# Hidden values in pairs, weights loaded from two queues, rows transposed by a transfer, and a new order of work

## The chip, the core and the metric

The kernel runs on one core of one Trainium2 chip. The metric is the device time of one execution in microseconds (us). TensorE (PE) multiplies matrices, VectorE (DVE), ScalarE (ACT) and GpSimd (POOL) work element by element, and SyncE (SP) issues the transfers (DMAs). Before the change three executions took 2250.82, 2253.48 and 2256.40 us, the median is 2253.48 us.

## The reference, cut to what matters

For 16 batches of 512 rows and 512 columns: a layer norm, a cross attention with 16 heads over 120 context rows, a residual, a second layer norm, and a gated feed-forward net whose four operands are rounded to a 4-bit grid in blocks of 16 values.

```python
x = x + tanh(g_xattn[0]) * xattn(layernorm(x), ctx, ctx, fside, mask, wq, bq, wk, bk, wv, bv, wo, bo)
x = x + tanh(g_ffn[0]) * ffn(layernorm(x), w_gate, w_up, w_down)

def fp4_quant_dequant(x):              # blocks of 16 along the last dimension
    scale = max(max(abs(xb)) / 6, 1e-12)
    return GRID[searchsorted(MID, abs(xb / scale))] * sign(xb) * scale

gate = fp4_linear(x, w_gate)           # (rows, 512) -> (rows, 1408)
y = fp4_linear(x, w_up)
h = silu(gate) * y                     # 1408 hidden values to a row
return fp4_linear(h, w_down)           # quantises h too, 88 blocks of 16
```

In the attention `attn = softmax(q k^T / sqrt(32) + mask) * fside` is multiplied with `v`, and the result with `wo`.

## The kernel before, in words

The 8192 rows are 64 tiles of 128 rows; four tiles are a batch. Every product is made of three f16 products (high by high, high by low, low by high), so each operand stands in two f16 parts. The weights stay in SBUF. They are quantised and transposed in a prologue, in 16 jobs that are spread over four steps before tile 0 (`weights(0)` to `weights(3)` in each step, `job_of`).

The rest is a software pipeline. Each engine runs `step(T)` for T from -4 to 65, and in step T it works on several tiles at once: the norm of the rows of tile T+4 (`rows_in`, `rows_normal`, `rows_low`), the query projection and the scores of T+3, the softmax of T+2, the attention times values, the output projection, the residual (`middle`), the second norm and the quantising of the rows of T+1, gate and up (`f1(0)` to `f1(5)` on PE, `silu` on ACT, `mult` on DVE) of T, and the quantising of the hidden values and the down projection of T-1. `output` adds the down projection of T-2 to the residual. A step whose tile is the first of a batch (c = 0) also projects the keys, c = 2 the values, and c = 3 transposes the next batch's context.

The order of the pieces within a step is written out by hand at the end of each engine's `step`, with one list for the steps of the prologue (T < 0) and one for all others. Engines run in order and are held together by semaphores alone, so a piece that waits holds up everything behind it on its engine. On SP all transfers stand in one queue.

Names for what follows: `h` are a row's 1408 hidden values, `hsc` the 88 block scales, `hhl` the two f16 parts on the grid, `hT` (in the memory of `ha`) these parts transposed for the down projection. `quantise` (L294) makes them in six pieces: `hidden_scales` (L317 is the largest magnitude of each block), `h_values` (L323, L325), `h_row`, `h_rounding` (L337), `h_to_grid` (L341) and `h_products` (L346). In `h` value j of block b stands at j*88 + b, so L317 reads every block with a step of 88 words (352 bytes). `xn` are the rows after the first norm; PE transposes them (L1411) into the PSUM tile `ps_t`, and ACT (L797) and DVE (L1212) take the high and the low f16 part from there. `qs` and `ks` are the queries and keys laid out anew, by 12 transfers each (L498, L512). The quantised rows reach `xqT`, the probabilities `pT` and the hidden values `hT` through transposing transfers (L445, L462, L434).

Of the kernel before, what the change touches and what calls it, by code (L numbers as in the profile page):

```python
# [86 lines left out]
def program(nc, x, ctx, fside, mask, g_xattn, g_ffn, wq, wqb, wk, wkb, wv, wvb, wo, wob,  # L87
# [18 lines left out]
    with ExitStack() as stack:  # L106
# [43 lines left out]
        xn = sb("xn", [P, D])  # L150
        xTh, xTl = sb("xTh", [P, KT, P], F16), sb("xTl", [P, KT, P], F16)
# [8 lines left out]
        v32 = xn  # L160
# [18 lines left out]
        hsp = sb("hsp", [P, 2, HB], F16)  # L179
        hrow = sb("hrow", [P, 4])  # L180
# [26 lines left out]
        d_parts = (xh[:, 0:DB], xl[:, 0:DB])  # L207
# [54 lines left out]
        xt_pe, xt_hi, xt_lo = sem("xt_pe"), sem("xt_hi"), sem("xt_lo")  # L262
# [22 lines left out]
        XQ_N, HQ_N = 7, 10  # L285
# [8 lines left out]
        def quantise(ve, step, n, T, absolute, parted, src, amax_view, v, a, hilo, sc, sp, nb, row):  # L294
# [4 lines left out]
            amax, scale, inv = (sc[:, i, :] for i in range(3))  # L299
            k = [0]  # L300
# [8 lines left out]
            def over(s):  # L309
                return s.unsqueeze(1).to_broadcast([P, BLOCK, nb])  # L310

            v3, a3 = (y.rearrange("p (j b) -> p j b", j=BLOCK) for y in (v, a))
            both = hilo.rearrange("p s (j b) -> p s j b", j=BLOCK)
            grid3 = both[:, 1, :, :]

            def scales():
                done(nc.vector.tensor_reduce(amax, amax_view, AX.X, ALU.max, apply_absolute_value=True))  # L317
                after()
                done(nc.vector.tensor_scalar(scale, amax, 1.0 / 6.0, 1e-12, ALU.mult, ALU.max))

            def values():
# [3 lines left out]
                done(nc.vector.scalar_tensor_tensor(v3, src, TIE, over(inv), ALU.mult, ALU.mult))  # L325
# [17 lines left out]
            def products():  # L343
                after()
                ve.wait_ge(parted, T.at(PARTS, PARTS))
                done(nc.vector.tensor_tensor(both, grid3.unsqueeze(1).to_broadcast([P, 2, BLOCK, nb]),  # L346
                                             sp[:, :, :].unsqueeze(2).to_broadcast([P, 2, BLOCK, nb]), ALU.mult))
# [315 lines left out]
        def _(ac):  # L663
# [821 lines left out]
```

## Time and profile before

| | before |
|---|---|
| median of three executions | 2253.48 us |
| the profiled execution | 2251.02 us |
| its span | 2249.2 us (1.8 us of the time lie around it) |
| PE busy | 1999.8 us, 89% |
| DVE busy | 2077.5 us, 92% |
| ACT busy | 1279.4 us, 57% |
| POOL busy | 1389.9 us, 62% |
| DMA queue of SP | 49.0% of 16 engines' span |
| mean granted clock of PE | 0.973 |

Busy time is the union of an engine's instructions. PE's instructions overlap and their ends are modelled, so its share says only where it stands still. The kernel has three parts: the prologue until the hidden values of tile 0 are first reduced at 250.5 us, some 1850 us in which the pipeline is full, and a tail of some 147 us in which it empties. Two engines are nearly always busy, so which of the two ends a step has to be read step by step.

### The profile page before, as it was taken

Reading aid. Unit: us, or ns where it says so; the run is one execution under the profiler, and the core shown is the slowest. Engines: PE = TensorE matmul, PEld = TensorE weight load, DVE = VectorE, ACT = ScalarE, POOL = GpSimd, SP = SyncE. Lnnn points to the kernel's source line nnn. Section 1 sums busy time; section 2 is a strip of 40 time slices with the busy share of each in tenths; the row PEclk is TensorE's granted clock in tenths of the full one; section 3 lists DMA queues with packets and bytes.
Section 4 is the critical chain, followed back from the end, with each engine's and each line's share of the span. In section 5 each row is a group of like instructions: output and inputs, shape, how many; then the busy total and the mean of one; then the engine's idle time right before and its main releaser. Section 6 shows DMA issues by size and latency. Waiting matters only on the chain.

```text
span 2249.2 us, 47873 instructions
## 1 busy us (share of the span) xinstructions
PE 1999.8 (89%) x16200; PEld 1136.9 (51%) x16200; DVE 2077.5 (92%) x4858; ACT 1279.4 (57%) x3430; POOL 1389.9 (62%) x1505
## 2 busy tenths in 40 slices
PE   0245899999999999999999999999999999999995
PEld 0234555555555555555555555555555555555442
DVE  6988899999999999999999999999999999999984
ACT  2456656665566555665566656565656656566520
POOL 2333576676766667666766667666676666766621
PEclk9956999999999999999999999999999999999997
DMA  7012445555555545555555545556454555545531
GB/s 254 14 33 50 88 101 96 110 111 101 99 102 106 118 89 103 104 111 102 101 101 105 120 94 102 100 111 115 95 110 90 117 110 101 101 98 105 99 64 35
DMA packets 700933, 222.98 MB, mean 99 GB/s; under 512 B 676752, under 2 KB 676752, under 8 KB 700688
## 3 DMA queue, kind: packets, MB, share of 16 engines
q1 hardware_dynamic: 700688, 219.93, 49.0%
q8 instruction: 128, 2.10, 0.4%
q14 instruction: 117, 0.96, 0.1%
HBM read 41.95 MB, written 16.78 MB: 26 GB/s over the span
## 4 chain that ended last, share of the span: by engine, by line
PE 46%; DVE 21%; SPq 12%; issue 6%; DMA 5%; POOL 2%; ACT 1%; DVEq 0%; POOLq 0%; ACTq 0%
PE ps_d L1262 7%; PE ps_d L1264 7%; PE ps_d L1263 7%; SPq L498 6%; PE ps_f L1262 6%; PE ps_f L1263 6%; PE ps_f L1264 6%; DMA ha<-hhl 5%; SPq L512 5%; DVE hsc L317 4%; PE ps_s L1357 2%; DVE h L325 1%; DVE h L1068 1%; DVE hhl L346 1%; DVE xn L1107 1%
## 5 line engine op out<-in xcount | busy, mean ns | idle before, releaser
L1262 PE MATMUL ps_f<-WGU,xqT 128*128 128x512 f16 (+1 forms) x1536 | 557.2, 363 | 36.1 <-DVE h L1068 35.8
L1263 PE MATMUL ps_f<-WGU,xqT 128*128 128x512 f16 (+1 forms) x1536 | 556.0, 362 | 0.0
L1264 PE MATMUL ps_f<-WGU,xqT 128*128 128x512 f16 (+1 forms) x1536 | 555.9, 362 | 0.0
L737 ACT ACTIVATE sg<-ps_f,un 128x256 f32<-128x256 f32 (+1 forms) x384 | 174.5, 454 | 594.8 <-PE ps_f L1264 594.0
L595 POOL TENSOR_TENSOR se<-se,gp 128x480 f32<-128x480 f32 x256 | 353.7, 1382 | 212.5 <-ACT se L769 212.5
L769 ACT ACTIVATE se<-se,nmax 128x120 f32<-128x120 f32 x1024 | 389.9, 382 | 64.1 <-DVE nmax L1089 63.1
L599 POOL TENSOR_TENSOR se<-se,rden 128x480 f32<-128x480 f32 x256 | 253.6, 991 | 234.6 <-DVE rden L1119 224.3
L1262 PE MATMUL ps_d<-WD,ha 128*128 128x512 f16 x704 | 268.2, 381 | 33.7 <-DMA ha<-hhl 33.6
L1263 PE MATMUL ps_d<-WD,ha 128*128 128x512 f16 x704 | 267.4, 380 | 0.0
L1264 PE MATMUL ps_d<-WD,ha 128*128 128x512 f16 x704 | 267.3, 380 | 0.0
L1262 PEld LDWEIGHTS ps_f<-WGU,xqT 128*128 128x128 f16 x1536 | 150.2, 98 | 195.3 <-DVE h L1068 52.3
L619 POOL TENSOR_TENSOR xin<-xin,boB 128x512 f32<-128x512 f32 x64 | 160.9, 2514 | 134.2 <-DVE xn L1107 134.2
L1089 DVE CUSTOM_DVE_ANT_0 se<-ps_s,neg 128x120 f32<-128x120 f32 x1024 | 223.7, 277 | 16.1 <-PE ps_s L1357 15.1
L317 DVE TENSOR_REDUCE hsc<-h 128x88 f32<-128x1408 f32 x64 | 231.8, 3621 | 2.2
L1264 PEld LDWEIGHTS ps_f<-WGU,xqT 128*128 128x128 f16 x1536 | 150.5, 98 | 154.8 <-issue 1.4
L1263 PEld LDWEIGHTS ps_f<-WGU,xqT 128*128 128x128 f16 x1536 | 150.6, 98 | 136.3 <-issue 1.1
L769 ACT ACTIVATION_READ_ACCUMULATOR se<-se,nmax 128x1 f32 x1024 | 191.6, 187 | 0.0
L1068 DVE SCALAR_TENSOR_TENSOR h<-ps_f,un,sg 128x256 f32<-128x256 f32 (+1 forms) x384 | 174.1, 453 | 13.2 <-ACT sg L737 13.1
L1262 PE MATMUL ps_p<-xTh,Wq 128*128 128x128 f16 x1024 | 180.0, 222 | 0.8 <-DVE xTl L1212 0.8
L1263 PE MATMUL ps_p<-xTl,Wq 128*128 128x128 f16 x1024 | 179.9, 222 | 0.0
L1264 PE MATMUL ps_p<-xTh,Wq 128*128 128x128 f16 x1024 | 179.7, 222 | 0.0
L642 POOL TENSOR_TENSOR qlo<-p,qhi 128x512 f16<-128x512 f32 x64 | 150.4, 2350 | 12.9 <-ACT qhi L817 10.8
(177 smaller groups left out, 4588.0 us busy)
## 6 DMA issues: line engine op xcount, KB each, us to landing
xin<-in_x SPq DMA_DIRECT2D x64, 256.0 KB, 3.0
qs<-qhi SPq DMA_DIRECT2D x512, 32.0 KB, 1.9
out_rows<-x SPq DMA_DIRECT2D x64, 256.0 KB, 2.7
qs<-qlo SPq DMA_DIRECT2D x256, 32.0 KB, 1.9
cx<-in_ctx SPq DMA_DIRECT2D x16, 240.0 KB, 3.5
mraw<-in_mask_BxSxS_ik SPq DMA_DIRECT2D x64, 60.0 KB, 2.6
gp<-in_fside_BxSxS SPq DMA_DIRECT2D x64, 60.0 KB, 2.8
ks<-khi SPq DMA_DIRECT2D x128, 30.0 KB, 1.9
```

The costliest lines, as they stand in the source:

```text
L317: done(nc.vector.tensor_reduce(amax, amax_view, AX.X, ALU.max, apply_absolute_value=True))
L595: pool.tensor_tensor(e, e, gp[:, r, :].unsqueeze(1).to_broadcast([P, 4, SK]), ALU.mult)\
L599: pool.tensor_tensor(e, e, rden[:, r, 4 * u:4 * u + 4].unsqueeze(2) .to_broadcast([P, 4, SK]), ALU.mult).then_inc(pr_ok, 1)
L619: pool.tensor_tensor(xin[:, X.ring(4), :], xin[:, X.ring(4), :], boB[:, :], ALU.add)\
L642: pool.tensor_tensor(qlo[:, :, :], p32[:, :].rearrange("p (m r) -> p m r", r=P), qhi[:, :, :], ALU.subtract).then_inc(q_low, 1)
L737: act.activation(sg[:, c % 2, 0:w], ps_f[c % 2][:, 0:w], ACT.Silu, scale=un[:, 4:5])\
L769: last = act.activation(e, e, ACT.Exp, bias=nmax[:, r, i:i + 1], scale=-1.0, accum_out=den[:, r, i:i + 1])
L1068: vec.scalar_tensor_tensor(dst, ps_f[c % 2][:, w:2 * w].rearrange("p (j b) -> p j b", j=BLOCK), un[:, 5:6], sg[:, c % 2, 0:w].rearrange("p ...
L1089: last = vec.tensor_tensor_reduce(se[:, j * SK:(j + 1) * SK], ps_s[u % 2][:, i * SK:(i + 1) * SK], neg[:, r, :], -1.0, 3.4e38, ALU.add, AL ...
L1262: mm(out_, a[0], b[0], start=first, stop=False)
L1263: mm(out_, a[0], b[1], start=False, stop=False)
L1264: return mm(out_, a[1], b[0], start=False, stop=last)
```

## The change

- Pairs. The hidden values of a row are laid out as (j, b, e), j of 8, b of 88, e of 2: two values of one block stand side by side. The largest magnitude is taken over j and e. The scale's inverse is written out twice to the pair (`twice`, L334 of the changed kernel) and multiplied in a plain product (L337); POOL writes its scale parts twice. The weights are brought to the same order in the prologue: `down_halves` takes the place of one product by two, and ACT's copy (`pair_out`) reads its PSUM tile in another order. `hrow` gets two buffers.
- Two queues. In the prologue ACT issues the loads of `w_up`, the context and the small tensors; SP those of the projections, `w_down` and `w_gate`.
- The normalised rows. DVE writes them to PSUM (`ps_t`); ACT and DVE split them from there into `xp`, and a transposing transfer of SP (`rows_t`) makes `xT`. PE's four f32 transposes are gone. `v32` moves from the memory of `xn` to `ps_a`.
- `queries` on SP issues the eight transfers of `qhi` without waiting for the low part, and waits before the four of `qlo`.
- Order. All lists are new, and the steps behind the last tile (T of 64 and 65) have short lists of their own on SP and DVE.

```diff
+        xp = sb("xp", [P, 2, D], F16)
+        xT = sb("xT", [P, 2 * KT, P], F16)
+        xTh, xTl = xT[:, 0:KT, :], xT[:, KT:2 * KT, :]
...
-                done(nc.vector.tensor_reduce(amax, amax_view, AX.X, ALU.max, apply_absolute_value=True))
+                done(nc.vector.tensor_reduce(amax, amax_view, AX.X if run == 1 else AX.XY, ALU.max,
+                                             apply_absolute_value=True))
...
+                    done(nc.vector.tensor_scalar(twice.rearrange("p (b e) -> p b e", e=run),
+                                                 inv.unsqueeze(2).to_broadcast([P, nb, run]), TIE, None, ALU.mult))
+                    after()
+                    done(nc.vector.tensor_tensor(v3, v3, over(twice), ALU.mult))
...
+        def down_halves(r, y):
+
+            inv = d_inv[:, r * HB:(r + 1) * HB].unsqueeze(1).unsqueeze(3).to_broadcast([P, BLOCK // 4, HB, 2])
+            dst = y.rearrange("p (t j b e) -> p t j b e", t=2, j=BLOCK // 4, e=2)
+            src = wd32[:, r, :].rearrange("p (b t e j) -> p t j b e", t=2, j=BLOCK // 4, e=2)
+            return [(dst[:, t, :, :, :], src[:, t, :, :, :], inv) for t in range(2)]
...
             for c in range(NCH):
...
+                load_gu(sp, 0, w_gate, c)
...
+                def rows_t():
+                    X = T + 4
+                    if steps_of(X):
+                        sp.wait_ge(xt_lo, X.at(1, 1))
+                        hold()
+                        if (X + -1).begun():
+                            sp.wait_ge(qp_pe, (X + -1).at(1, 1))
+                            hold()
+                        sp.dma_start_transpose(xT[:, :, :], xp[:, :, :].rearrange("p s n -> p (s n)"))\
+                            .then_inc(xt_in, 16)
...
-                        for part, src in enumerate((qhi, qlo, qhi)):
+                        for part, src in ((0, qhi), (2, qhi), (1, qlo)):
+                            if part == 1:
+                                hold()
+                                sp.wait_ge(q_low, Q.at(1, 1))
...
-                if T.begun():
-                    loads(); side(); store(); keys(); queries(); hidden_t(); probs_t(0); probs_t(1)
+                if T.begun() and not steps_of(T):
+                    hidden_t(); store()
+                elif T.begun():
+                    loads(); keys(); store(); queries(); side(); hidden_t(); rows_t(); probs_t(0); probs_t(1)
                     quantised_t()
...
+            for c in range(NCH):
+                load_gu(ac, 1, w_up, c)
             ac.wait_ge(small_in, 96)
...
-                        act.activation(xTh[:, :, :], ps_t[:, :].rearrange("p (m r) -> p m r", r=P),
-                                       ACT.Copy, scale=X_FACTOR).then_inc(xt_hi, 1)
+                        act.activation(xp[:, 0, :], xn[:, :], ACT.Copy, scale=X_FACTOR).then_inc(xt_hi, 1)
...
+                    hidden_magnitude(); weights(1); silu(0); weights(2); silu(1); silu(2); weights(3)
+                    prob_hi(0); silu(3); silu(4); rows_hi(); context_hi(); row_magnitude(); prob_hi(1)
...
+                if T.begun() and not steps_of(T):
+                    hidden_scales(); h_values(); h_row(); h_rounding(); h_to_grid(); h_products(); output()
...
-                        for m in range(KT):
-                            last = tr(ps_t[:, m * P:(m + 1) * P], xn[:, m * P:(m + 1) * P], ident[:, :])
...
-                    query_projection(); attend(0); attend(1); attend(2); weights(0); weights(1); attend(3)
-                    f1(0); output_projection(); f1(1); f1(2); keys_values(); context_t(); rows_t(); f1(3)
-                    f1(4); scores(0); f1(5); weights(2); scores(1); down(0, 0, 4); scores(2); down(1, 4, 8)
-                    scores(3); weights(3); down(2, 8, IT)
+                    query_projection(); attend(0); attend(1); attend(2); attend(3); weights(0); f1(0); f1(1)
+                    output_projection(); weights(1); f1(2); f1(3); scores(0); f1(4); context_t(); scores(1)
+                    keys_values(); f1(5); scores(2); down(0, 0, 4); down(1, 4, 8); weights(2); weights(3)
+                    scores(3); down(2, 8, IT)
```

DVE at the head of a step in the full pipeline, where `ps_d` is the down projection, `rden` the softmax's inverse sums, `aTl` the low part of the attention, `st` and `mv` the first norm's statistics. Before:

```order
L1188 SCALAR_TENSOR_TENSOR x<-ps_d,hrow,x 128x512
L317 TENSOR_REDUCE hsc<-h 128x88
L319 TENSOR_SCALAR hsc<-hsc 128x88
L1119 RECIPROCAL rden<-den 128x4
L1195 SCALAR_TENSOR_TENSOR aTl<-ps_a,aTh 128x512
L323 RECIPROCAL hsc<-hsc 128x88
L325 SCALAR_TENSOR_TENSOR h<-h,hsc 128x1408
L328 TENSOR_REDUCE hrow<-hsc 128x1
```

And now, with the changed kernel's line numbers:

```order
L1245 SCALAR_TENSOR_TENSOR x<-ps_d,hrow,x 128x512
L322 TENSOR_REDUCE hsc<-h 128x88
L325 TENSOR_SCALAR hsc<-hsc 128x88
L1179 RECIPROCAL rden<-den 128x4 x2
L329 RECIPROCAL hsc<-hsc 128x88
L334 TENSOR_SCALAR hsc<-hsc 128x176
L337 TENSOR_TENSOR h<-h,hsc 128x1408
L340 TENSOR_REDUCE hrow<-hsc 128x1
L342 RECIPROCAL hrow<-hrow 128x1
L344 TENSOR_SCALAR hrow<-hrow,un 128x1
L1252 SCALAR_TENSOR_TENSOR aTl<-ps_a,aTh 128x512
```

The low part of the attention, which the output projection needs, has moved from behind the block maxima to behind the whole of `h_values` and `h_row`; one instruction (L334) is new.

SP in one step of the full pipeline, from the store of finished rows on. Before:

```order
L485 DMA out_rows<-x 128x512
L498 DMA qs<-qhi 32x4x128 x4
L498 DMA qs<-qlo 32x4x128 x4
L498 DMA qs<-qhi 32x4x128 x4
L434 DMA_TRANSPOSE ha<-hhl 128x22x128
L462 DMA_TRANSPOSE pT<-ph 128x16x128 x2
L445 DMA_TRANSPOSE xqT<-xhl 128x8x128
```

Now:

```order
L512 DMA out_rows<-x 128x512
L528 DMA qs<-qhi 32x4x128 x8
L528 DMA qs<-qlo 32x4x128 x4
L432 DMA mraw<-in_mask_BxSxS_ik 128x120
L433 DMA gp<-in_fside_BxSxS_0 128x120
L450 DMA_TRANSPOSE ha<-hhl 128x22x128
L472 DMA_TRANSPOSE xT<-xp 128x8x128
L489 DMA_TRANSPOSE pT<-ph 128x16x128 x2
L461 DMA_TRANSPOSE xqT<-xhl 128x8x128
```

The transfers of `qhi` now stand together, the loads of mask and factors have come from the head of the step to ahead of the hidden values' transfer, and a fifth transposing transfer stands between those of the hidden values and the probabilities.

DVE behind the last tile, from the last product of gate and up (L1068, now L1128) to the end. Before:

```order
L1068 SCALAR_TENSOR_TENSOR h<-ps_f,un,sg 128x16x8
L1188 SCALAR_TENSOR_TENSOR x<-ps_d,hrow,x 128x512
L317 TENSOR_REDUCE hsc<-h 128x88
L319 TENSOR_SCALAR hsc<-hsc 128x88
L323 RECIPROCAL hsc<-hsc 128x88
L325 SCALAR_TENSOR_TENSOR h<-h,hsc 128x1408
...
L346 TENSOR_TENSOR hhl<-hhl,hsp 128x2816
L1188 SCALAR_TENSOR_TENSOR x<-ps_d,hrow,x 128x512
```

Now:

```order
L1128 SCALAR_TENSOR_TENSOR h<-ps_f,un,sg 128x8x16
L322 TENSOR_REDUCE hsc<-h 128x88
L325 TENSOR_SCALAR hsc<-hsc 128x88
L329 RECIPROCAL hsc<-hsc 128x88
L334 TENSOR_SCALAR hsc<-hsc 128x176
L337 TENSOR_TENSOR h<-h,hsc 128x1408
...
L358 TENSOR_TENSOR hhl<-hhl,hsp 128x2816
L1245 SCALAR_TENSOR_TENSOR x<-ps_d,hrow,x 128x512 x2
```

The output of the last tile but one no longer stands ahead of the last tile's quantising.

## Rows read from the trace of the kernel before

**Rows 1.** Four steps of PE (c = 3, 0, 1, 2); window, length, busy times by engine
```profile
1194.00:1224.75 30.75, 29.63 (x238) 16.48 (x237) 29.95 (x71) 18.33 (x49) 20.60 (x23) 1.00 0.49 97
1224.75:1256.25 31.50, 31.50 (x282) 18.62 (x281) 30.15 (x77) 19.99 (x57) 24.27 (x25) 1.00 0.55 103
1256.25:1288.00 31.75, 29.40 (x235) 15.99 (x234) 29.80 (x73) 20.17 (x60) 21.14 (x24) 1.00 0.58 114
1288.00:1319.42 31.42, 31.42 (x246) 17.68 (x245) 30.26 (x75) 17.89 (x49) 20.82 (x24) 1.00 0.50 100
```

**Rows 2.** The full pipeline and two late steps, and all reductions of L317 over h
```profile
250.50:2102.34 1851.84, 1796.71 (x14648) 1011.99 (x14647) 1773.12 (x4353) 1125.48 (x3120) 1257.29 (x1373) 1.00 0.54 104
...
2162.24:2190.00 27.76, 25.32 (x122) 11.81 (x123) 21.32 (x30) 5.35 (x9) 5.88 (x11) 1.00 0.22 46
2190.00:2217.42 27.42, 23.65 (x102) 10.27 (x99) 14.71 (x18) 4.01 (x7) 4.76 (x5) 0.88 0.17 36
...
L317 DVE TENSOR_REDUCE hsc<-h x64: 3599/3620/3630, 250.5 to 2217.4; 128x88 f32<-128x1408 f32 x64
```

**Rows 3.** Waits between 250.5 and 2102.34 us: total, times, longest
```profile
PE ps_f L1262 <- DVE h L1068: 28.5, 30, 1.0
PE ps_d L1262 <- DMA ha<-hhl: 13.9, 16, 2.3
PE ps_t L1411 <- DVE xn L1107: 10.7, 21, 1.1
...
SPq L379 <- POOL qlo L642: 110.8, 44, 2.7
```

**Rows 4.** Groups of DVE by line and form: busy us, mean ns of one
```profile
L317 DVE TENSOR_REDUCE hsc<-h 128x88 f32<-128x1408 f32 x64 | 231.8, 3621 | 2.2
...
L1068 DVE SCALAR_TENSOR_TENSOR h<-ps_f,un,sg 128x256 f32<-128x256 f32 x320 | 152.2, 476 | 12.5 <-ACT sg L737 12.4
...
L1212 DVE SCALAR_TENSOR_TENSOR xTl<-ps_t,xTh 128x512 f16<-128x512 f32 x64 | 43.9, 686 | 0.0
...
L1107 DVE TENSOR_SCALAR xn<-xin,mv,rstd 128x512 f32<-128x512 f32 x64 | 34.2, 535 | 1.1 <-POOL rstd L583 1.1
...
L1068 DVE SCALAR_TENSOR_TENSOR h<-ps_f,un,sg 128x128 f32<-128x128 f32 x64 | 21.9, 342 | 0.7 <-ACT sg L737 0.7
...
L878 DVE TENSOR_REDUCE xn<-WD 128x88 f32<-128x1408 f32 x4 | 6.5, 1618 | 4.7 <-DMA WD<-in_L_ffn_w_down 4.7
```

**Rows 5.** One DVE instruction beside one of POOL, in time: start, duration
```profile
27.96 4.08 POOL L551 TENSOR_TENSOR Wq<-xin,Wq 128x2048 f16<-128x2048 f32 x1 [10.39 <-ACT xin L710]
...
29.59 2.65 DVE L883 TENSOR_SCALAR xn<-xn 128x352 f32<-128x352 f32 x1
34.66 0.34 DVE L885 TENSOR_SCALAR xv<-xv 128x352 f32<-128x352 f32 x1
```

**Rows 6.** PE at the four f32 transposes of a c = 2 step
```profile
1179.10 0.60 PE L1411 MATMUL ps_t<-ident,xn 128*128 128x128 f32 x4
1179.53 0.38 PE L1262 MATMUL ps_f<-WGU,xqT 128*128 128x512 f16 x1
```

**Rows 7.** DVE and SP in the c = 1 step of rows 1
```profile
1270.76 1.61 DVE L346 TENSOR_TENSOR hhl<-hhl,hsp 128x2816 f16<-128x2816 f16 x1
...
1272.29 2.54 SPq L498 DMA_DIRECT2D qs<-qhi  x4
1274.95 3.38 SPq L434 DMA_TRANSPOSE ha<-hhl  x1
```

**Rows 8.** DVE and ACT behind the last tile
```profile
2209.91 0.35 DVE L1068 SCALAR_TENSOR_TENSOR h<-ps_f,un,sg 128x128 f32<-128x128 f32 x1 [0.72 <-ACT sg L737]
2216.63 0.75 DVE L1188 SCALAR_TENSOR_TENSOR x<-ps_d,hrow,x 128x512 f32<-128x512 f32 x1 [6.37 <-PE ps_d L1264]
...
2223.76 1.38 ACT L669 ACTIVATE ha<-h 128x1408 f32<-128x1408 f32 x1 [13.88 <-DVE h L325]
```

**Rows 9.** Waits of DVE before 72.66 us
```profile
DVE pT L878 <- DMA WGU<-in_L_ffn_w_up: 7.1, 3, 4.6
```

More of the change, by code:

```diff
@@ L292, in program, with quantise @@
         d_banks = [y[:, :].bitcast(F16).rearrange("p (m r) -> p m r", r=P) for y in (ps_d, ps_f[1], ps_f[0])]
-        def quantise(ve, step, n, T, absolute, parted, src, amax_view, v, a, hilo, sc, sp, nb, row):
+        def quantise(ve, step, n, T, absolute, parted, src, amax_view, v, a, hilo, sc, sp, nb, run, row):
             amax, scale, inv = (sc[:, i, :] for i in range(3))
+            twice = sc[:, 4:6, :].rearrange("p i b -> p (i b)")
             k = [0]
@@ L557, in _ @@
             low(1)
+            low(2); low(3)
             po.wait_ge(inv_ok, 1)
             down(0); down(1)
-            low(2); low(3)
             all_max(6, 4, 6)
@@ L563, in _, with scale_parts, wide, part @@
             pool.memset(ph[:, :, :, :, SK:P], 0.0).then_inc(pad_ok, 1)
-            def scale_parts(T, ready, parted, sc, sp, fac):
+            def scale_parts(T, ready, parted, sc, sp, fac, run):
+                def wide(y):
+                    if run == 1:
+                        return y
+                    return y.unsqueeze(2).to_broadcast([P, y.shape[1], run])
+                def part(i):
+                    if run == 1:
+                        return sp[:, i, :]
+                    return sp[:, i, :].rearrange("p (b e) -> p b e", e=run)
                 scale, sf, c9, d9 = (sc[:, i, :] for i in (1, 3, 4, 5))
@@ L699, in pair_out @@
                     lo = i // n * nb * BLOCK + (i % n) * P
-                    act.activation(dst[:, :, lo:lo + P], g_banks[t], ACT.Copy).then_inc(wt_out, 1)
+                    run = n * P // 2
+                    for z in range(0, P, run):
+                        last = act.activation(
+                            dst[:, :, lo + z:lo + z + run].rearrange("p m (a e) -> p m a e", e=2),
+                            g_banks[t][:, :, z:z + run].rearrange("p m (e a) -> p m a e", e=2), ACT.Copy)
+                    last.then_inc(wt_out, 1)
             ac.wait_ge(w_fac, 1)
@@ L710, in _ @@
                 act.activation(y3, y3, ACT.Copy, scale=wfa[:, j:j + 1]).then_inc(w_mul, 1)
+            magnitude(0, ha[:, :], h[:, 0, :])
             def step(T):
```

218 lines of the change are left out of this document (106 added, 112 removed).

## The prediction

> **What bounds the kernel now.** I read busy time by stage first. In 1851.84 us of full pipeline [rows 2] DVE works 1773 us and PE, less its idle time, nearly as much; ACT (1125) and POOL (1257) have a third to spare. The 64 reductions start 250.5 to 2217.4 us; the last four fall behind 2102.34, so the full part is 59 intervals of 31.39 us, or 125.55 us to a batch. Then I cut one batch into its steps [rows 1], whose sum is 125.42. In c = 0 and c = 2, which carry keys and values, PE is busy from end to end (31.50 of 31.50, 31.42 of 31.42): PE bounds them. In c = 3 and c = 1 it is busy 29.63 and 29.40 and stands still 1.1 and 2.35 us, while DVE lacks 0.8 us in c = 3. The waits [rows 3] say for what: for DVE's product of gate and up (28.5 us in 30 waits, about one in each c = 3 and c = 1 step), for the hidden values' transfer (13.9 in 16), for `xn` (10.7 in 21). So DVE bounds c = 3. In c = 1 it is DVE and SP: the hidden values are finished at 1270.76 + 1.61 = 1272.37, but their transpose starts to issue at 1274.95, behind four query transfers [rows 7]. SP itself has waited for `qlo` 2.5 us at a time (110.8 in 44) [rows 3].
>
> Gains can thus come from DVE in two steps of four, from PE in the other two; what both save counts in all.
>
> **PE.** The four f32 transposes go. The first of them starts at 1179.10, the next product at 1179.53 [rows 6], so they hold the engine 0.43 us, 0.45 with their start. PE then needs 29.63 - 0.45 = 29.18, 31.05, 28.95 and 30.97 us in c = 3, 0, 1, 2: 120.15 to a batch, the floor.
>
> **DVE, per step.**
> - Reduction over `h`: 3.62 us now for 1408 values, 2.57 ns each, with a hop between all of them; the contiguous reduction of a weight row with the same shape takes 1.62 [rows 4]. The new one hops behind each pair. Nothing in before shows runs of two. The product L1068 writes `h` in runs of 16 or 8 values at (476 - 342)/128 = 1.05 ns a value [rows 4], so hops behind runs of 8 cost nothing. Bounds: 1.62 and 3.62; if each of the 704 hops still cost the excess (3.62 - 1.62)/1408 = 1.42 ns, 2.6. I take 1.65, a gain of 1.97, because the row of runs of 8 is nearer to a run of 2 than to none: it also switches place all the time and shows no excess.
>
> By the Trainium skill ("Vector Engine (DVE) Microarchitecture Reference", the section on measured stream behaviour, the access granule) a port streams at full rate when it finds at least two adjacent 4-byte words on an 8-byte boundary. By that the reduction is about 1.5 us and a stride of single words costs more, as the 2.57 ns row shows; no row of before has runs of two.
>
> - `twice` (L334), one source, 176 values: the product of one source with 352 values took 0.34 [rows 5]. Bounds 0.1 to 0.35; I take 0.30. The first fence of the change shows it stands ahead of the big product L337.
> - The same kind of instruction took 2.65 us where it started at 29.59 beside POOL's L551, which ran from 27.96 to 32.04: it ended 0.2 us behind it [rows 5]. POOL is busy 68% of the full pipeline [rows 2]. So L334 can be held, at worst by a whole POOL instruction, some 2.3 us; hidden scale parts of POOL come after it, but the query's and softmax's instructions may lie beside it. I charge 0.3 on average, 0 to 1.2.
>
> That speaks against the change, and the Trainium skill ("SBUF — State Buffer", the section on SBUF's two separate sides) says why: some VectorE forms and GpSimd take a shared port pair as a lock for a whole instruction, and the loser blocks. The 2.65 against 0.34 agrees. By it alone every step in which L334 meets a POOL product pays up to that product's rest.
>
> - The first norm writes PSUM. It takes 535 ns now, into SBUF [rows 4]; an instruction that reads PSUM takes 686 ns for the same 512 values [rows 4]. Taken at +0.15, bounds 0 to 0.15; the product behind it keeps its 0.69.
> - The four other big pieces keep their shapes.
>
> Net -1.97 + 0.30 + 0.30 + 0.15 = -1.2 us (bounds -1.9 and +1.5). DVE's need is its busy time plus the 0.8 us of gaps that c = 3 shows: 29.55 in c = 3, 29.75 in c = 0, 29.40 in c = 1, 29.86 in c = 2.
>
> **Queues.** In c = 1 SP is the second limit. The eight `qhi` transfers now issue while POOL makes `qlo` (the second fence), 8 x 0.64 from four in 2.54 us [rows 7] = 5.1 us, which hides the 2.5 us wait; the transpose then starts when the hidden values are ready. The two loads behind the queries wait for nothing that is late. The new transpose `rows_t` stands behind the hidden values', so it does not delay them, but probabilities and quantised rows stand behind it. Its issue I size by that of the hidden values (3.38 [rows 7] for 22 blocks) at 8/22, 1.2 us; it needs DVE's low part, and the probabilities of the next step wait for it. They have the rest of the step as cover; if that fails PE's `attend` waits, 1.2 us a step. The low part of the attention stands some three DVE instructions later than before (the first fence), but the output projection has moved behind a second part of gate and up, so I cost it nothing. POOL writes double-width parts, +0.5 us against 9 us of slack.
>
> **A batch.** The larger need of each step: 29.55 + 31.05 + 29.40 + 30.97 = 120.97, plus 0.13 for the changes of bound, 121.1. From 125.55 that is 4.45; the 59 intervals are 14.75 batches: 65.6 us.
>
> **The edges.** The four late steps run from output through the hidden values to the down projection (27.76 and 27.42 us [rows 2]), with DVE's reduction on the chain: 4 x 1.5 = 6 us.
> Behind the last tile, DVE now starts the reduction when the last product is done, 2209.91 + 0.35 = 2210.3 [rows 8], not at 2217.42 [rows 2]: the output with its 6.37 us wait for PE comes later (the third fence). ACT's magnitude must still wait until the down projection of tile 62 has left `ha`, about 2216.55, where it now starts at 2223.76 [rows 8]: -7.2 us. The shorter reduction is hidden there.
> Prologue: DVE waits 7.1 us for loads of `w_up` [rows 9]; a second queue takes up to that, less what splitting the same transfer bandwidth leaves, so -5; the new lists -3. ACT now issues loads before it computes, and copies in two pieces, which may cost up to 12; -20 to +12, I take -8.
>
> **Sum.** 65.6 + 6 + 7.2 + 8 = 87 us. The profiled execution has 2249.2 of span in 2251.02: 2164. The median of the three is 2.46 above it: 2166.5, say 2167.
>
> **Rivals.**
> B, half of the gain. Each hop costs, the reduction takes 2.6, so DVE nets -0.25: 30.5, 31.05, 30.35, 30.97 = 122.9. The new lists leave PE 0.3 us a step of new waits (before has 0.5 us/step of them, so moving pieces can well cost that): 124.1. 1.45 x 14.75 = 21, edges 19: 2251 - 40 + 2.5 = 2213. For it: nothing shows runs of two. Against it: runs of 8 are free. Chance 0.18.
> C, slower. ACT's `rows_hi` now stands behind `silu(4)`, which waits for PE's fifth part of gate and up; DVE's `rows_low` waits for `rows_hi`, and everything behind it in DVE's list, and SP's probabilities, with it. The price is one stall a step; from 87/64 = 1.36 us on it eats everything, at 2 us the time is 2251 - 87 + 128 + 2.5 = 2294. For it: DVE has no slack in c = 3 [rows 1]. Against: PE works just ahead of DVE's products there, so what silu waits for, DVE's own product waits for too. 0.06.
> D, the layout does not speed the reduction (3.62 stays), while L334 and its wait are paid: DVE +0.75, 31.5 + 31.7 + 31.35 + 31.81 = 126.4, +12; edges -16: 2249.5, no change. Against it: the contiguous row. 0.05.
> The forecast, A, has 0.71.
>
> A's own range is 2130 (floor of 120.15, so 80 us; 37 at the edges) to 2195 (DVE net -0.6). With B the range is 2130 to 2220. No change is within 0.3%, 6.8 us. Faster 0.89 (A, B), same 0.05 (D), slower 0.06 (C).
>
> **What will show it.** The reduction near 1.65 us, L334 at 0.3 or, where held, above 1; steps near 29.5, 31.1, 29.4 and 31.0; PE's waits for DVE's product and for the transfer gone in c = 3 and c = 1; hardly any wait of SP for `qlo`; ACT's magnitude of the last tile right behind PE. I am wrong if DVE's busy time falls by under 0.8 us a step, if PE shows a new wait (for `xT`, `pT`, or `aTl`) in many steps, or if DVE waits for `rows_hi`.

## The result and the profile after

The changed kernel takes 2212.28 us (median of 4, 2209.95 to 2213.13), the kernel before beside it 2252.15. The ratio is 0.9829, 95% interval 0.9812 to 0.9845: faster by 1.7%. The forecast was 2167, a gain of 86 us; the gain is 40. The time lies within the whole range given, but outside the forecast's own range (2130 to 2195). It is almost on rival B, by luck: the runs show that B's reason is not the cause.

| | before | after |
|---|---|---|
| span of the profiled execution | 2249.2 us | 2211.2 us |
| DVE busy | 2077.5 us, 92% | 1983.8 us, 90% |
| PE busy | 1999.8 us, 89% | 1965.7 us, 89% |
| ACT busy | 1279.4 us | 1268.0 us |
| POOL busy | 1389.9 us | 1360.5 us |
| DMA queue of SP | 49.0% | 55.2% |
| mean granted clock of PE | 0.973 | 0.977 |

Cut where the prediction cut it, by the starts of DVE's reductions over `h`:

| part | forecast | measured | from, to |
|---|---|---|---|
| prologue, to the first reduction | -8 | +3.7 | 250.5, 254.24 |
| 59 intervals of full pipeline | -65.6 | -31.1 | 1851.84, 1820.75 |
| late steps, to the last product of gate and up | -6 | -2.9 | 107.57, 104.71 |
| tail, from there to the end of the span | -7.2 | -7.8 | 39.29, 31.50 |
| sum | -86.8 | -38.1 | |

So 34.5 us are missing in the full pipeline and 11.7 in the prologue. The mean of the 14 or 15 intervals of each kind says where in the pipeline:

| step | before | forecast | after |
|---|---|---|---|
| c = 0 | 31.39 | 31.05 | 31.05 |
| c = 1 | 31.82 | 29.40 | 32.11 |
| c = 2 | 31.44 | 30.97 | 31.06 |
| c = 3 | 30.89 | 29.55 | 29.24 |

Three steps are where they were forecast within 0.3 us, and c = 1 lacks 2.7 us, 15 times 40 us.

Windows of four neighbouring steps (c = 1, 2, 3, 0) and of the full pipeline in the changed kernel; columns as in [rows 1], which show the same kinds of step of before (window, length, busy time of PE, of its weight loads, of DVE, ACT and POOL, then PE's granted clock and the share and GB/s of the DMA engines):

```profile
1241.09:1273.73 32.64, 30.25 (x233) 15.96 (x231) 27.84 (x75) 18.17 (x53) 19.36 (x24) 0.95 0.55 109
1273.73:1305.64 31.91, 31.05 (x245) 17.21 (x243) 29.55 (x76) 20.57 (x63) 20.64 (x24) 1.00 0.67 126
1305.64:1334.70 29.06, 28.98 (x237) 16.12 (x235) 28.38 (x75) 17.17 (x46) 20.04 (x24) 1.00 0.59 104
1334.70:1365.62 30.92, 30.92 (x281) 18.17 (x279) 28.98 (x74) 19.89 (x57) 22.04 (x25) 1.00 0.63 123
254.24:2074.99 1820.75, 1768.36 (x14379) 987.32 (x14380) 1686.63 (x4411) 1114.53 (x3119) 1220.97 (x1373) 1.00 0.61 114
```

In c = 3 and c = 0 PE now works from end to end. DVE has dropped to 28.6 us a step (1686.63/59; before 30.05). In c = 1 both stand still: DVE works 27.84 of 32.64 us.

Waits of the changed kernel in the full pipeline (total, times, longest), against [rows 3]:

```profile
DVE se L1149 <- POOL neg L651: 46.3, 23, 4.0
...
PE ps_s L1414 <- DMA qs<-qlo: 32.2, 16, 3.3
...
PE ps_d L1319 <- DMA ha<-hhl: 11.6, 12, 2.1
```

PE's waits for DVE's product (28.5 us before) and for `xn` are gone, and SP's for `qlo` too. Two new ones stand in their place: DVE's first maximum (L1149) waits for the masked term `neg`, and PE's first scores (L1414) for the low queries. Of these, 41.6 and 32.0 us lie in the 15 steps with c = 1, one wait of each in every one.

SP in the c = 1 step of the first window, with the ends of the two waits (DVE at 1261.14, PE at 1259.17):

```profile
1240.80 5.13 SPq L542 DMA_DIRECT2D ks<-khi  x8
1245.97 2.53 SPq L542 DMA_DIRECT2D ks<-klo  x4
1248.63 1.35 SPq L512 DMA_DIRECT2D out_rows<-x  x1
1250.11 5.11 SPq L528 DMA_DIRECT2D qs<-qhi  x8
1255.33 2.52 SPq L528 DMA_DIRECT2D qs<-qlo  x4
1258.03 0.45 SPq L432 DMA_DIRECT2D mraw<-in_mask_BxSxS_ik  x1
1258.52 0.43 SPq L433 DMA_DIRECT2D gp<-in_fside_BxSxS  x1
1259.07 3.53 SPq L450 DMA_TRANSPOSE ha<-hhl  x1
...
1260.68 0.29 POOL L651 TENSOR_SCALAR neg<-mraw 128x120 f32<-128x120 int32 x1 [4.28 <-DMA gp<-in_fside_BxSxS]
...
1261.14 0.28 DVE L1149 CUSTOM_DVE_ANT_0 se<-ps_s,neg 128x120 f32<-128x120 f32 x1 [3.13 <-POOL neg L651]
...
1259.17 0.38 PE L1414 MATMUL ps_s<-ks,qs 96*128 96x120 f16 x4 [2.39 <-DMA qs<-qlo]
```

SP issues one transfer behind the other from the head of the step to 18 us into it. The queries' low part ends with the 25th of them, and mask and factors are the last two. Nothing in the row waits for an engine; the row itself is the chain. In the chain of work that ended last, SP's issues have 23% of the span; before they had 12%.

### The profile page after: what moved, and what is told of

It reads as the page before. It is cut to its first block, busy times and chain, and to the rows that moved or that the text cites. A ratio compares the mean times of both kernels' runs of the same rounds, so it can differ in the third digit from the quotient of the medians.

```text
span 2211.2 us, 47544 instructions
## 1 busy us (share of the span) xinstructions
PE 1965.7 (89%) x15944; PEld 1107.3 (50%) x15944; DVE 1983.8 (90%) x4924; ACT 1268.0 (57%) x3432; POOL 1360.5 (62%) x1507
## 3 DMA queue, kind: packets, MB, share of 16 engines
q1 hardware_dynamic: 765001, 233.05, 55.2%
## 4 chain that ended last, share of the span: by engine, by line
PE 40%; SPq 23%; DMA 8%; POOL 7%; DVE 6%; issue 4%; ACT 4%; POOLq 0%; DVEq 0%; ACTq 0%
SPq L528 13%; PE ps_f L1319 5%; SPq L542 5%; PE ps_f L1320 5%; PE ps_f L1321 5%; PE ps_d L1319 5%; PE ps_d L1320 5%; PE ps_d L1321 5%; DMA ha<-hhl 4%; POOL se L640 2%; DMA gp<-in_fside_BxSxS 2%; POOL se L636 2%; ACT p L868 2%; DMA xqT<-xhl 1%; PE ps_p L1320 1%
## 5 line engine op out<-in xcount | busy, mean ns | idle before, releaser
L792 ACT ACTIVATE sg<-ps_f,un 128x256 f32<-128x256 f32 (+1 forms) x384 | 168.3, 453 | 561.4 <-PE ps_f L1321 560.7
L636 POOL TENSOR_TENSOR se<-se,gp 128x480 f32<-128x480 f32 x256 | 307.9, 1203 | 122.0 <-ACT se L824 122.0
L640 POOL TENSOR_TENSOR se<-se,rden 128x480 f32<-128x480 f32 x256 | 290.3, 1134 | 109.8 <-DVE rden L1179 87.5
L1149 DVE CUSTOM_DVE_ANT_0 se<-ps_s,neg 128x120 f32<-128x120 f32 x1024 | 224.1, 276 | 65.9 <-POOL neg L651 48.1
L1128 DVE SCALAR_TENSOR_TENSOR h<-ps_f,un,sg 128x256 f32<-128x256 f32 (+1 forms) x384 | 169.0, 452 | 15.8 <-ACT sg L792 15.1
L1319 PE MATMUL ps_p<-xT,Wq 128*128 128x128 f16 x1024 | 178.8, 222 | 0.6 <-DMA xT<-xp 0.6
L1320 PE MATMUL ps_p<-xT,Wq 128*128 128x128 f16 x1024 | 178.7, 221 | 0.0
L1321 PE MATMUL ps_p<-xT,Wq 128*128 128x128 f16 x1024 | 178.5, 221 | 0.0
L660 POOL TENSOR_TENSOR xin<-xin,boB 128x512 f32<-128x512 f32 x64 | 83.0, 1297 | 143.6 <-DVE ps_t L1167 143.6
L683 POOL TENSOR_TENSOR qlo<-p,qhi 128x512 f16<-128x512 f32 x64 | 74.5, 1164 | 154.9 <-ACT qhi L871 154.9
L1186 DVE TENSOR_TENSOR ph<-se,ph 128x960 f16<-128x960 f32 x128 | 149.2, 1166 | 2.5 <-ACT ph L803 0.4
```

What stands on the lines that cost most here:

```text
L636: pool.tensor_tensor(e, e, gp[:, r, :].unsqueeze(1).to_broadcast([P, 4, SK]), ALU.mult)\
L640: pool.tensor_tensor(e, e, rden[:, r, 4 * u:4 * u + 4].unsqueeze(2) .to_broadcast([P, 4, SK]), ALU.mult).then_inc(pr_ok, 1)
L792: act.activation(sg[:, c % 2, 0:w], ps_f[c % 2][:, 0:w], ACT.Silu, scale=un[:, 4:5])\
L1128: vec.scalar_tensor_tensor(dst, ps_f[c % 2][:, w:2 * w].rearrange("p (j b) -> p j b", j=BLOCK // 2), un[:, 5:6], sg[:, c % 2, 0:w].rearran ...
L1149: last = vec.tensor_tensor_reduce(se[:, j * SK:(j + 1) * SK], ps_s[u % 2][:, i * SK:(i + 1) * SK], neg[:, r, :], -1.0, 3.4e38, ALU.add, AL ...
L1186: vec.tensor_tensor(ph[:, u, 1, :, 0:SK], se[:, 8 * u * SK:8 * (u + 1) * SK].rearrange("p (h k) -> p h k", k=SK), ph[:, u, 0, :, 0:SK], AL ...
```

## The experiments

Where an experiment is compared step by step, the figures are the same means as above (c = 0, 1, 2, 3), from one profiled execution each. The kernel before, measured beside each run, took 2246.9 to 2250.9 us there against 2252.15 above, so two runs are best compared by their ratios; their times in us can be off by some 5 us.

**Mask and factors first.** SP's list in a full step:

```diff
-                    loads(); keys(); store(); queries(); side(); hidden_t(); rows_t(); probs_t(0); probs_t(1)
+                    loads(); side(); keys(); store(); queries(); hidden_t(); rows_t(); probs_t(0); probs_t(1)
```

> The changed kernel, with the two loads of mask and factors put back ahead of the keys' and queries' transfers on SP. In the changed kernel the c = 1 step takes 32.1 us instead of the forecast 29.4, and in each of the 15 such steps DVE waits 2.8 us for the masked term and PE 2.1 us for the low queries' transfer. Theory M (the mask loads alone hold the step): DVE's wait goes, c = 1 falls by 2.5 us or more, the time to about 2212 - 40 = 2172. Theory Q (SP's queue of 24 transfers holds it, whatever stands behind them): the loads push the low queries back by 0.9 us, PE waits 0.9 us longer, the c = 1 step keeps 31.5 to 33 us, the time stays within 2200 to 2225.

Measured: 2218.31 us, ratio to before 0.9867 (0.984 to 0.9895). The steps are 31.25, 32.57, 31.26, 28.94. Waits in its full pipeline:

```profile
DVE se L1149 <- PE ps_s L1414: 50.8, 43, 3.1
PE ps_s L1414 <- DMA qs<-qlo: 40.8, 15, 3.7
```

DVE no longer waits for the mask; it waits for PE, and PE for the low queries, 2.7 instead of 2.1 us a time. Theory M falls. Which of the two waits is named is a matter of order within one row of transfers.

**Store behind the queries.**

```diff
-                    loads(); keys(); store(); queries(); side(); hidden_t(); rows_t(); probs_t(0); probs_t(1)
+                    loads(); keys(); queries(); side(); store(); hidden_t(); rows_t(); probs_t(0); probs_t(1)
```

> The changed kernel, with the store of finished rows (1.35 us of issue) put behind queries, mask and factors on SP. Theory Q: all that c = 1 waits for comes 1.35 us earlier, so each of the 15 c = 1 steps gets 1.3 us shorter, 20 us in all, to about 2192; other steps, which PE bounds, do not move. Theory M the same at most. If something else than SP's queue holds c = 1 (DVE's own work), the time stays at 2212.

Measured: 2212.17 us, ratio 0.9837 (0.9818 to 0.9856): no gain, where 20 us were expected. c = 1 is 31.80, only 0.3 shorter, and c = 3 is 0.16 longer.

```profile
DVE se L1149 <- POOL neg L651: 30.6, 21, 2.6
PE ps_d L1319 <- DMA ha<-hhl: 29.4, 25, 3.0
...
PE ps_s L1414 <- DMA qs<-qlo: 16.8, 16, 2.3
```

The wait for the low queries is halved, and the one for the hidden values' transfer, which now stands behind the store, rises from 11.6 to 29.4 us. In c = 1 the two waits of PE add up to 39.7 us, after 42.9 in the changed kernel: from the first key to the hidden values' transfer SP issues without a gap, so a new order mostly chooses who waits. The expectation was wrong in counting the head of the row alone, and in the price of the store. The 1.35 us of the fence above are its longest issue in c = 1; in the median of those steps it is 0.51. From the first key's issue to the end of the last query's the row fell from 17.1 to 16.3 us in the median.

**Fewer key transfers.** From the second batch on, 9 of the 12 transfers that lay out the keys are left out:

```diff
                         for part, src in enumerate((khi, khi, klo)):
-                            for a in range(4):
+                            for a in range(1 if N.b else 4):
```

> The changed kernel with part of the work left out: from the second batch on only 3 of the 12 transfers that lay out the keys are made. This takes 9 x 0.64 = 5.8 us off SP's queue in each of 15 c = 1 steps and nothing off any engine. Theory Q: the c = 1 step falls from 32.1 to the 29.4 that was forecast from PE and DVE alone, 2.7 x 15 = 40 us, to about 2172. Theory D (DVE, with its new and held instructions, needs 31 us or more in c = 1): at most 1 us a step, not under 2197.

Measured: 2165.67 us, ratio 0.9629 (0.9611 to 0.9648). The steps are 31.01, 29.32, 30.91, 29.16. The same c = 1 step as above, in the columns of [rows 1]:

```profile
1218.03:1247.26 29.23, 28.93 (x240) 16.03 (x238) 27.85 (x74) 18.12 (x52) 20.09 (x24) 1.00 0.58 112
```

PE is busy 28.93 of 29.23 us. With 5.8 us less of issuing, c = 1 is what PE and DVE alone were forecast to give (29.40), the gain of the full pipeline over before is 76.8 us, and no step but c = 1 has moved by more than 0.15. SP's issues have 11% of the chain that ended last instead of 23%. The first reduction stays at 254.20. Theory D falls, theory Q holds.

**Keys issued by ACT.** All work is done; eight of the twelve leave SP's row:

```diff
-                        for part, src in enumerate((khi, khi, klo)):
+                        for part, src in (((0, khi),) if T.begun() else enumerate((khi, khi, klo))):
...
+                def keys_out():
+                    N = T + 3
+                    if T.c == 1 and steps_of(N) and T.begun():
+                        ac.wait_ge(k_act, N.b * 5 + 5)
+                        ac.wait_ge(k_low, N.b + 1)
...
+                        for part, src in ((1, khi), (2, klo),):
...
-                    hidden_magnitude(); weights(1); silu(0); weights(2); silu(1); silu(2); weights(3)
+                    hidden_magnitude(); weights(1); silu(0); weights(2); silu(1); keys_out(); silu(2); weights(3)
```

> The changed kernel, with 8 of the 12 key transfers of each c = 1 step issued by ACT, between the second and the third part of silu, where ACT waits 4.4 us for PE. All work is done. Theory Q: SP's queue loses 5.1 us, so c = 1 falls nearly as with most key transfers left out (29.3): 29.5 to 30, the time to about 2172 (2166 to 2180). Rival R (the transfers wait for each other wherever they are issued, or ACT is held by issuing): c = 1 stays above 31, the time above 2195.

Measured: 2171.56 us, ratio 0.9646 (0.9626 to 0.9666); steps 31.28, 29.40, 30.92, 29.17. ACT in a c = 1 step of it:

```profile
1228.88 2.05 ACTq L909 DMA_DIRECT2D ks<-khi  x3
1230.95 2.63 ACTq L909 DMA_DIRECT2D ks<-klo  x4
1233.70 0.47 ACT L792 ACTIVATE sg<-ps_f,un 128x256 f32<-128x256 f32 x1 [4.75 <-PE ps_f L1333]
```

An issue costs ACT about what it costs SP (2.63 us for four here, 2.53 above), and the eight fill the gap in which ACT waits for PE: the next silu starts 0.1 us behind the last of them, mostly 0.3 to 0.5 us later than PE would have let it. Rival R falls: all transfers are made and the step is short, so the limit was the time of one engine's issues, not the transfers.

**One queue in the prologue.** All loads are on SP again, in before's order (`load_gu(sp, 1, w_up, c)` behind `load_gu(sp, 0, w_gate, c)` in each chunk).

> The changed kernel, with all loads of the prologue on SP again in the order of before. The first reduction of the hidden values came at 254.2 us instead of the forecast 242.5; DVE reached the first rounding of the weights at 80.6 us against 72.7 before. Theory L (two queues share one bandwidth, so the small loads and those of w_down and the first w_gate land later): this point comes back to about 73 us and the time falls by 6 to 8 us, to about 2205. Rival (the new order of POOL and ACT in the prologue is what is late): the time stays at 2212 or grows by up to 5.

Measured: 2198.37 us, ratio 0.9778 (0.9756 to 0.98). The first reduction comes at 241.02 instead of 254.24 us, DVE's first rounding of the weights at 68.91 instead of 80.63. That is more than the 6 to 8 us of theory L, and the rival falls.

**w_up alone back on SP.**

```diff
             for c in range(NCH):
                 load_gu(sp, 0, w_gate, c)
+                load_gu(sp, 1, w_up, c)
...
-            for c in range(NCH):
-                load_gu(ac, 1, w_up, c)
```

> The changed kernel, with the loads of w_up on SP again; the seven small loads and the context stay on ACT. The single queue for all gained 13 us in the first reduction (254.2 to 241.0) and 14 in the time. Theory L (the large loads of w_up beside those of w_down and w_gate delay what is needed first): nearly all of it comes back, to 2198 to 2202. Rival (ACT is held by its issues and the small loads come late): less than half, 2206 or more.

Measured: 2192.53 us, ratio 0.9751 (0.9727 to 0.9774), first reduction 240.1. So all of it hangs on the 11 loads of `w_up`. The cause is not what theory L says, though. ACT, POOL and DVE in the prologue of the changed kernel:

```profile
6.94 31.52 ACTq L401 DMA_DIRECT2D WGU<-in_L_ffn_w_up  x11
38.49 1.28 ACT L724 ACT_TABLE_LOAD   x1 [38.49 <-issue]
...
44.00 4.07 POOL L582 TENSOR_TENSOR Wq<-xin,Wq 128x2048 f16<-128x2048 f32 x1 [21.23 <-ACT xin L764]
54.24 0.38 POOL L571 PARTITION_ALL_REDUCE wsc<-wmp  x1 [6.16 <-issue]
...
54.72 0.15 DVE L944 TENSOR_SCALAR wsc<-wsc 128x1 f32<-128x1 f32 x1 [9.24 <-POOL wsc L571]
```

and POOL with `w_up` on SP, where ACT's scaled projections start at 23.88 instead of 39.89:

```profile
29.33 4.06 POOL L583 TENSOR_TENSOR Wq<-xin,Wq 128x2048 f16<-128x2048 f32 x1 [7.17 <-issue]
39.54 0.38 POOL L572 PARTITION_ALL_REDUCE wsc<-wmp  x1 [6.15 <-issue]
```

The eleven issues hold ACT for 31.52 us, 2.9 us each against 0.43 to 0.45 for the first small loads, so ACT computes nothing before 38.5. Its scaled projections come late, POOL's low part of them stands ahead of POOL's reduction over all partitions, and DVE waits 9.24 us for that: its step behind POOL's reduction moves by 14.6 us (54.72 against 40.08 with one queue). Loads land late too, as theory L says. DVE's fourth reduction over the w_down rows starts at 32.08 (before at 27.38), and its second reduction over the weights of gate and up ends at 45.48, with one queue at 40.05. That alone would have moved the step by 5.4 us, but it is hidden beside the later chain over ACT and POOL. The split is read from the traces; no run holds ACT without the extra loads.

**The pairs alone, and all but the pairs.** Two crossed runs. In the first the kernel before gets the layout in pairs and nothing else; in the second the changed kernel loses it.

> The kernel before with the pairs alone (layout of the hidden values and weights, L334, wide scale parts); loads, transposes by PE, transfers and all lists stay. The reduction takes 1.62 us, DVE's busy time falls by 1.2 us a step. PE bounds c = 0 and c = 2 and keeps them (31.3, 31.4); c = 3 falls from 30.9 to about 30.0, since PE's wait of 1.0 for DVE's product goes; c = 1 from 31.8 to about 31.0 by the same 0.9, unless SP's queue holds it: then it stays above 31.5. So 13 to 27 us in the full pipeline, 3 in the late steps and the tail: about 2228 (2222 to 2236). Rival: the old lists turn the shorter DVE piece into waits for others and nothing is gained: over 2242.

> The changed kernel, lists and all, with the hidden values laid out as before: the reduction takes 3.6 us, L334 and the wide scale parts are gone, the plain product is the one with a scalar again. DVE works 1.5 us more a step. In c = 1, where DVE waits 2.8 us for the mask, it is hidden; c = 3 (29.2, DVE bound) grows by 1.5, c = 0 and c = 2 (DVE waits there 0.9 us each) by 0.5 to 0.7: some 2.7 us a batch, 40 us, to about 2250. If the pairs are worth no more here than with the old lists (12 us), the time is 2225 or less.

Measured: the pairs alone 2238.69 us, ratio 0.9945 (0.9924 to 0.9967), 11 us below the kernel before beside it. In its trace the first reduction comes 5.2 us earlier (245.34), the full pipeline takes 4.2 us less; steps 31.40, 31.68, 31.43, 30.76, so c = 3 gained 0.13 us from a reduction that is 2.0 shorter. All but the pairs 2262.24 us, ratio 1.0055 (1.0032 to 1.0078), slower than before; steps 31.70, 32.74, 31.62, 30.53. DVE's wait in the first that before does not have:

```profile
DVE aTl L1242 <- ACT aTh L827: 66.0, 59, 1.4
```

In before's lists the low part of the attention stands right behind the reduction; DVE now gets there before ACT has made the high part, and waits 1.1 us a step of the 1.2 that its busy time falls by (30.05 to 28.81). In the new lists it stands six instructions later (the first fence of the change), and no such wait is left. The pairs are worth 11 us in the old order and 50 (2262 - 2212) in the new one; my expectations of 22 and 38 were off both ways.

**The old lists with the new work.** All engines get before's lists for the full steps, `rows_t` on SP behind `probs_t(1)`.

> The changed kernel with before's lists in all steps of the full pipeline; the transpose of the rows stands behind the probabilities' on SP, since DVE's low part comes late in those lists. Mask and factors load at the head of the step again and the scores come one part of gate and up later. If the new lists carry the gain of c = 3, c = 0 and c = 2 too, these steps grow by 0.5 us or more; if only the removed work carries it, they keep 29.2, 30.9 and 31.1. In c = 1 the low queries' transfers end 0.9 + 2.5 us later, so that step stays at 32 us or more. I expect 2212 to 2235; the rival (the new lists are what costs in c = 1) gives 2185 or less.

Measured: 2334.13 us, ratio 1.0373 (1.0342 to 1.0404), steps 33.34, 33.29, 32.28, 32.96; far beyond the expected 2235.

```profile
DVE aTl L1251 <- ACT aTh L839: 159.8, 59, 5.8
...
PE ps_p L1318 <- DMA xT<-xp: 83.4, 58, 4.0
```

The query projection waits 1.4 us in each step for the new transposing transfer, since DVE makes its low part near the end of the old list. The transfer is only free because the new list makes `rows_low` early. The rival (the new lists cost in c = 1) is not borne out here, but this run tests it weakly, since the new waits lie in its c = 1 steps too. What refutes it is that c = 1 took 29.32 and 29.40 us with the new lists once SP had fewer keys to issue.

**Both faults mended.** Keys from ACT with every load on SP; first with the store behind the queries, then without it, then with only 4 keys from ACT, and last with the small loads left on ACT.

> The same 8 key transfers from ACT, all loads of the prologue on SP as before, and the store of finished rows behind queries, mask and factors. If the parts add: 2172 less the 13 us of the single queue, about 2159 (2150 to 2170).

> All loads of the prologue on SP, 8 key transfers of each c = 1 step issued by ACT, the store of finished rows where the changed kernel has it. With the store behind the queries the steps c = 1 and c = 3 were 0.37 and 0.25 us longer (PE waited 18 us for the hidden values' transfer), which hid the gain of the single queue; here the parts should add: 2171.6 - 11 to 13 = about 2160 (2155 to 2165). If it stays at 2168 or more, the single queue costs elsewhere in the pipeline.

> The same with only 4 key transfers issued by ACT, 8 by SP: SP's queue loses 2.6 us in c = 1 instead of 5.1. If c = 1 is bound by SP until PE and DVE take over at 29.3, it is 32.1 - 2.6 = 29.5 to 30, and the time within 10 us of the kernel with 8: 2160 to 2170. If the delay is not proportional (transfers of the two queues wait for each other), c = 1 stays above 30.5 and the time above 2175.

> The changed kernel with its two faults mended at once: w_up's loads back on SP (the small loads stay on ACT), and 8 of the 12 key transfers of each c = 1 step issued by ACT. Alone the first gave 20 us and the second 41. If they are the two causes of the miss and independent, the time is 2212 - 61 = 2151 (2146 to 2157). If part of the 20 us of the first came from an easier c = 1 step (there PE waited 25 instead of 32 us), they overlap and the time is about 2158, as with all loads on SP.

| run | us | ratio, interval | first reduction | c = 0, 1, 2, 3 |
|---|---|---|---|---|
| 8 keys, store late | 2171.21 | 0.9647 (0.9622 to 0.9672) | 241.6 | 31.07, 29.77, 31.02, 29.42 |
| 8 keys | 2158.44 | 0.9593 (0.9576 to 0.9609) | 241.3 | 31.06, 29.47, 30.97, 29.19 |
| 4 keys | 2158.22 | 0.9596 (0.958 to 0.9612) | 241.8 | 31.11, 29.58, 30.98, 29.18 |
| 8 keys, small loads on ACT | 2159.76 | 0.9597 (0.9577 to 0.9617) | 240.6 | 31.22, 29.55, 30.95, 29.23 |

The late store costs 12 to 13 us once SP is relieved. Moving 2.6 us of issuing is as good as moving 5.1: from 32.1 down to 29.5 SP bounds c = 1, and there PE and DVE take over. The two faults account for the miss: mended together they give 2158 to 2160, 4.0 to 4.1% below before and some 7 us below the forecast. The two prologue runs differ by 6 us (2198.37 and 2192.53), and nothing of that is left once the keys are moved. This difference is not clear of noise, as the intervals of the two ratios overlap (0.9756 to 0.98, 0.9727 to 0.9774). Their traces show c = 1 at 32.28 and 31.62, but one is of the slowest execution of its four (2204.22) and the other of the fastest (2188.38), and PE's granted clock fell in 5 of the 15 steps in the one and in 2 in the other. Whether c = 1 is shorter with the small loads on ACT stays open.

## Why the prediction was wrong

- **The reduction over pairs**: right. It takes 1.62 us in the median of 64 (1.65 forecast), against 3.62 [rows 4].
- **L334**: right. 0.252 at least, 0.485 in the median, 0.94 at most, so the wait behind POOL is some 0.23 us (0.3 charged). Forecast 0.60 in all, 0.49 measured. In 61 of the 64 it starts while POOL's product with the softmax's inverse sums runs, and ends 0.10 to 0.11 us behind it; the three others took 0.252.
- **First norm into PSUM**: 804 ns, not 685: +0.27, with a bound of 0.15 that did not hold it. It was taken from an instruction that reads PSUM. Against it the second norm, which still writes SBUF, fell from 1259 to 873 ns on average in the full pipeline, which the sum did not count; DVE's net is -1.47 instead of -1.2 us a step. The upper bound of that net, +1.5, was also added up short: 0 + 0.35 + 1.2 + 0.15 is +1.7.

```profile
L322 DVE TENSOR_REDUCE hsc<-h x64: 1583/1620/1621, 254.2 to 2180.1; 128x88 f32<-128x1408 f32 x64
...
L334 DVE TENSOR_SCALAR hsc<-hsc x64: 252/485/939, 257.7 to 2182.7; 128x176 f32<-128x176 f32 x64
...
L1167 DVE TENSOR_SCALAR ps_t<-xin,mv,rstd x64: 800/804/812, 102.5 to 2059.0; 128x512 f32<-128x512 f32 x64
```

- **PE's 0.45 us**: right, c = 0 and c = 2 fell by 0.34 and 0.38.
- **Queues, the step that failed.** The prediction said that in c = 1 "SP is the second limit", and then let it go: the early high queries hide "the 2.5 us wait; the transpose then starts when the hidden values are ready", and "The two loads behind the queries wait for nothing that is late". The wait that was to be hidden does not exist in this step. SP's 44 waits for `qlo` [rows 3] all lie in steps with c = 0, 2 and 3 (14, 15 and 15). In c = 1 the keys stand ahead of the queries, and in before POOL had the low part ready at 1265.11, ahead of the first query transfer:

```profile
1262.67 2.44 POOL L642 TENSOR_TENSOR qlo<-p,qhi 128x512 f16<-128x512 f32 x1
...
1266.84 2.83 SPq L498 DMA_DIRECT2D qs<-qhi  x4
```

  So the change took nothing out of SP's row in c = 1, and it put the store, mask and factors behind the keys, where they had stood ahead of them. In the changed kernel the hidden values' transpose starts 4.2 us after DVE has finished them, in the median of the 15 steps, where before it was 2.3; in the step above it starts at 1259.07, and DVE's last piece of them (L358) ended at 1252.71 + 1.61 = 1254.32.

  What was not done is to add the row up, and then to ask who waits for each end. From the first key's issue to the end of the last query's it takes 17.1 us in the median of the 15 steps (16.5 to 18.9), where 24 issues of 0.64 and the store of 0.51 give 15.9. The scores (moved one part of gate and up forward in PE's list) wait for the low queries, and DVE's maxima for the mask, which the change put from the head of the row behind it. With 5.1 us taken from the row the step is 29.40, as forecast.
- **The low part of the attention** was costed at nothing for standing three DVE instructions later. It stands six later, but no wait for it shows, so the cost was right.
- **Prologue, forecast -8, measured +3.7**: wrong in its first term. I took a second queue to be worth 5 us and left ACT's 18 issues as an uncosted upper end of 12. The issues are the term: 31.5 us of ACT, 13 to 14 us at the first reduction. All the rest of the change together gave -9.5 (250.5 to 241.0 with one queue), where -3 was set down for the new lists alone. How much of it is the lists is not shown: the pairs alone, in before's lists, gave -5.2.

The Trainium skill ("DMA: Bandwidth & Descriptors", the section on issuing engines not being separate DMA queues) says that starting DMAs on several engines saves only the sequencer's time to initiate them. In the prologue this agrees: nothing is gained, and ACT's time is lost. It adds that this time is usually small beside the DMA itself. In c = 1 one issue takes 0.64 us of the 1.9 us until the transfer has landed, but 24 of them stood in a row and were the bound: four of them moved to another engine were worth 2.5 us of the step, and there the measurement decides.

- **Late steps** -2.9 for -6: the term was twice too large. The late step of 27.76 us [rows 2] still takes 27.25, and PE, busy 25.32 of it before, is busy 25.49 of it now. The step ahead of it even grew, from 29.35 to 29.91, with a granted clock of 0.94 in it instead of 1.00. What bounds these steps was not tried.
- **Tail** -7.8 for -7.2: right, and by its mechanism. DVE starts the last reduction at 2180.08, 0.03 us behind the last product, and ACT's magnitude waits for PE, not for DVE:

```profile
2186.83 1.38 ACT L710 ACTIVATE ha<-h 128x1408 f32<-128x1408 f32 x1 [7.16 <-PE ps_d L1321]
```

- **Rivals.** B gave 2213, the right number by the wrong way: its reduction of 2.6 us is refuted, and its new waits of PE are 2.1 us in one step of four rather than 0.3 in each. That the forecast's total missed by 45 us and B's by 1 says nothing for B's mechanism. C is refuted: DVE waits for `rows_hi` 4.0 us in all. D is refuted by the 1.62 us.

## What to carry to other kernels

Sum each in-order queue by itself, issues included, step by step, and name who waits for the last entry of each run; a queue called "the second limit" becomes the first as soon as the first is relieved. A shorter instruction pays only if the work behind it is ready: the same 2 us were worth 11 or 50 us depending on the lists. An engine that computes should not issue a row of large loads ahead of its own work, but it can take a few small ones in a gap.

## What the runs showed of the hardware

- The time of an issue is not fixed. In the c = 1 steps of the changed kernel the store of 256 KB took 0.51 us to issue in the median and 1.35 us at most; behind the last tile of the kernel before it took 0.33 us.
- A second queue need not issue loads any faster. ACT's 11 loads of `w_up` took 31.52 us to issue, 2.9 us each, and SP's 11 of `w_gate` beside them 34.3. With all 22 on SP they took 33 us from first to last.
- A short VectorE instruction that starts beside a POOL product can be held to that product's end (L334 above: 0.485 us instead of 0.252, in 61 of 64).
- A wait of PE can cost more than its length. In 3 of the 15 c = 1 steps the granted clock fell after PE's wait for the low queries (2.4, 2.4 and 3.0 us); in a fourth, the first of the full pipeline, it fell earlier in the step, and waits of 2.5, 2.5 and 3.3 us in other steps were not followed by a fall. Windows of the changed kernel around one of the three:

```profile
1257.00:1259.20 2.20, 0.03 (x1) 0.03 (x2) 1.01 (x2) 0.29 (x1) 0.00 (x0) 1.00 0.30 50
1259.20:1264.00 4.80, 4.80 (x22) 2.07 (x23) 2.65 (x12) 0.13 (x1) 3.18 (x5) 0.64 0.91 174
1264.00:1273.73 9.73, 9.73 (x72) 5.71 (x70) 8.80 (x36) 7.62 (x26) 6.12 (x9) 1.00 0.75 133
```

  PE stood still for 2.2 us, then ran 4.8 us at a mean of 0.64, with products starting every 0.43 us instead of every 0.21, before it was back at full clock (2.4 GHz); the lower level is 1.2 GHz. That is about 1.7 us (4.8 x 0.36) on top of a wait of 2.4, though not all of it reaches the step: the four steps with a fall took 32.8 us on average, the eleven others 31.9. In five of the six runs with fewer key transfers on SP, 14 of the 15 c = 1 steps kept 1.00, all but the first; in the sixth it was 13.
- Reading rows in pairs costs DVE nothing over a contiguous read (1.62 us for both), while single words with a step cost 3.62.
